# Row pairs turned beside TensorE in a graph network's polynomial, convolutions and smoothing

### What is the reference?

```python
def _L1_gnn_ref(x, edge_index, edge_weight):          # "smoothing"
    src, dst, w = _gcn_norm(edge_index, edge_weight, n)   # with self loops of weight 1
    hh = x
    for _ in range(3):
        lx = x - _spmm(x, src, dst, w, n)
        y = x - gamma * 2.0 * (1.0 - LAMBDA_AMP) * lx
        x = hh + _proximal_l21(y - hh, gamma * LAMBDA_AMP)
    return x

def _L2_gnn_ref(x, edge_index, W1, b1, W2, b2):       # "polynomial"
    norm = deg_inv_sqrt[row] * deg_inv_sqrt[col]
    coeffs = jax.nn.softmax(W2 @ h + b2)
    result = coeffs[0] * x
    tx = x
    for k in range(1, 6):
        tx = jax.ops.segment_sum(norm[:, None] * tx[col], row, num_segments=N)
        result = result + coeffs[k] * tx
    return result

def _gcn_conv(x, src, dst, W, b):                     # "convolution", twice
    h = x @ W
    agg = jax.ops.segment_sum(h[src] * norm[:, None], dst, num_segments=N)
    return agg + h * (1.0 / deg)[:, None] + b
```

### Which lines change?

The loop over passes is unrolled in `spread`, which the polynomial and the convolutions share, and SyncE loads half rows as their casts come free. The nodes' parts exist twice (`parts[k % 2]`) in the polynomial. The steps after a pass run per pair of rows, in between the casts of later rows: none during the first 6 pairs, one pair's steps for each of the next 14, two pairs' for each of the last 5. At the start of a pass TensorE takes the first 48 blocks of two rows before it needs the last pair's values. VectorE casts 13 of 25 matrices, ScalarE 12. Nodes' own values are added by a matmul with the identity in the convolutions and in smoothing. A class `Spilled` treats two spilled tiles in one turn; its table is written after the first rows, its sums are zeroed a pass ahead, and its values are fetched before TensorE comes to it after the third pair (polynomial, convolutions) or the second (smoothing, as before). In smoothing VectorE scales 2 of 10 messages, the inputs have two sets of a row each, loaded as 20 and 30 matrices, and the sums lag the look-ups by 3 chunks instead of 2. `hh`, `sums`, `rest` and the second parts share memory that others used. The sort pads one more tile.

```diff
+    def write_table(self, eng, xs):
+        eng.dma_start(self.rows.rearrange("(p b) d -> p (b d)", b=NB), xs[:].rearrange("p b d -> p (b d)"))\
+           .then_inc(self.table, 16)
+    def clear(self, pool, first):
+        if first:
+            pool.memset(self.zeros[:], 0.0).then_inc(self.cleared, 1)
+            pool.wait_ge(self.cleared, 1)
+        pool.dma_start(self.y_rows.rearrange("(p z b) c -> p z (b c)", z=self.ZB, b=YB // self.ZB),
+                       self.zeros[:].unsqueeze(1).to_broadcast([TE, self.ZB, YB // self.ZB * D])).then_inc(self.zeroed, 16)
+    def on_pool(self, pool, k, n, y_sb):
+        pool.wait_ge(self.table, 16 * k + 16)
+        pool.wait_ge(self.zeroed, 16 * k + 16)
+        with pool.Fori(0, n) as t:
+            m = k * n + t
+            pool.dma_start(self.edges[:], self.sorted_rows[bass.ds(N_SLOTS + t * (2 * TE), 2 * TE), :]
+                           .rearrange("(i p) c -> p i c", i=2)).then_inc(self.got, 16)
+            pool.wait_ge(self.got, m * 16 + 16)
+            pool.sem_inc(self.taken, 1)
+            pool.tensor_copy(self.from_at[:], self.edges[:, :, self.gather]).then_inc(self.ids, 1)
+            pool.wait_ge(self.ids, m + 1)
+            pool.sem_inc(self.taken, 1)
+            for i in range(2):
+                pool.indirect_dma_start(out=self.of_node[:, i, :], out_offset=None, in_=self.rows,
+                                        in_offset=bass.IndirectOffsetOnAxis(self.from_at[:, i:i + 1], 0))\
+                    .then_inc(self.fetched, 16)
+            pool.wait_ge(self.ready, m + 1)
+            pool.sem_inc(self.taken, 1)
+            for i in range(2):
+                pool.indirect_dma_start(out=self.y_rows, out_offset=bass.IndirectOffsetOnAxis(self.to[:, i:i + 1], 0),
+                                        in_=self.total[:, i, :], in_offset=None, compute_op=ALU.add)\
+                    .then_inc(self.added, 16)
+                pool.wait_ge(self.added, m * 32 + (16 * i + 16))
+                pool.sem_inc(self.taken, 1)
+        pool.dma_start(y_sb[:].rearrange("p b d -> p (b d)"),
+                       self.y_rows[0:N_NODES, :].rearrange("(p b) c -> p (b c)", b=NB)).then_inc(self.y_in, 16)
 ...
+    def on_vector(self, dve, k, n):
+        STEPS = 6
+        with dve.Fori(0, n) as t:
+            m = k * n + t
+            i = [0]
+            def link(ins):
+                i[0] += 1
+                ins.then_inc(self.step, 1)
+                dve.wait_ge(self.step, m * STEPS + i[0])
+            dve.wait_ge(self.got, m * 16 + 16)
+            ids = self.edges[:, :, self.scatter]
+            dve.wait_ge(self.row_ids, m + 1)
+            link(dve.tensor_tensor(self.same[:], self.ps[0:TE, 0:2 * TE].rearrange("p (i e) -> p i e", i=2),
+                                   self.edges[:, :, self.scatter:self.scatter + 1].to_broadcast([TE, 2, TE]), ALU.is_equal))
+            link(dve.tensor_tensor(self.earlier[:], self.same[:], self.before[:].unsqueeze(1).to_broadcast([TE, 2, TE]),
+                                   ALU.mult))
+            link(dve.tensor_reduce(self.seen[:], self.earlier[:], AX.X, ALU.max))
+            link(dve.scalar_tensor_tensor(self.spare[:], self.lane_col[:].to_broadcast([TE, 2]), float(N_NODES), ids,
+                                          ALU.add, ALU.subtract))
+            link(dve.tensor_tensor(self.spare[:], self.spare[:], self.seen[:], ALU.mult))
+            dve.tensor_tensor(self.to[:], self.spare[:], ids, ALU.add)
+            dve.wait_ge(self.fetched, m * 32 + 32)
+            link(dve.tensor_tensor(self.msg[:], self.of_node[:],
+                                   self.edges[:, :, self.factor:self.factor + 1].to_broadcast([TE, 2, D]), ALU.mult))
+            dve.sem_inc(self.matched, 1)
+            dve.wait_ge(self.summed, m + 1)
+            dve.tensor_copy(self.total[:].rearrange("p i d -> p (i d)"), self.ps[0:TE, 256:256 + 2 * D])\
+               .then_inc(self.ready, 1)
+            dve.wait_ge(self.ready, m + 1)
+            assert i[0] == STEPS
 ...
+def spread(nc, tag, n_passes, matrix, gather, scatter, io, sorted_rows, rows, y_rows, n_pairs,
+           ident, ident16, xs, parts, sums, y_sb, before_vector, post, n_steps, own_edges):
+    PAIRS = NB // 2
     HR = NB // 2
-    N2 = 24
-    DVE_S = 15
+    DVE_S = 13
+    SPILL_AT, LATE, TWICE = 2, 6, 20
 ...
+                def load(row, u, h):
+                    sp.dma_start(mat[u][h][:].rearrange("p s d -> p (s d)"),
+                                 matrix[row, :, h * HR:(h + 1) * HR, :].rearrange("a p s d -> (a p) (s d)"))\
+                      .then_inc(loaded[u][h], 16)
+                def pair(k, p):
+                    for u in two:
+                        for h in two:
+                            if not at_start(k, p):
+                                for by in (cast_a, cast_v):
+                                    sp.wait_ge(by, 2 * number(k, p, u) + (h + 1 - 4))
+                                    sp.sem_inc(taken, 1)
+                            load(slice(2 * p + u, 2 * p + u + 1) if isinstance(p, int) else bass.ds(2 * p + u, 1), u, h)
+                for k in range(n_passes):
+                    pair(k, 0)
+                    with sp.Fori(1, PAIRS) as p:
+                        pair(k, p)
 ...
+                def pair(k, p):
+                    for u in two:
+                        if not at_start(k, p):
+                            act.wait_ge(row_done, number(k, p, u) - 1)
+                        for h in two:
+                            act.wait_ge(loaded[u][h], k * 16 * PAIRS + 16 * p + 16)
+                            act.activation(cast[u][h][:, DVE_S:HR, :], mat[u][h][:, DVE_S:HR, :], ACT.Copy)\
+                               .then_inc(cast_a, 1)
+                for k in range(n_passes):
+                    pair(k, 0)
+                    act.wait_ge(posted, PAIRS * (k + 1))
+                    spilled.write_table(act, xs)
+                    with act.Fori(1, PAIRS) as p:
+                        pair(k, p)
 ...
+                def blocks(k, p, u, begin, end):
+                    for b in range(begin, end):
+                        if b in (0, HR):
+                            for by in (cast_a, cast_v):
+                                pe.wait_ge(by, 2 * number(k, p, u) + (b // HR + 1))
+                        if isinstance(p, int) and p == 0 and u == 0 and b % 10 == 0:
+                            pe.wait_ge(posted, PAIRS * k + min(b + 10, EARLY) // 2)
+                        last = nc.tensor.matmul(ps[u][:, 0:3 * D], cast[u][b // HR][0:NL, b % HR, :],
+                                                parts[k % 2][:, b].rearrange("p i d -> p (i d)"),
+                                                start=b == 0, stop=b == NB - 1 and not own_edges)
+                    return last
 ...
+                def first_pair(k):
+                    for u in two:
+                        if k > 0:
+                            pe.wait_ge(row_kept, number(k, 0, u) - 1)
+                        blocks(k, 0, u, 0, EARLY)
+                    pe.wait_ge(posted, PAIRS * k + PAIRS)
+                    for u in two:
+                        last = blocks(k, 0, u, EARLY, NB)
+                        if own_edges:
+                            last = own(k, 0, u)
+                        last.then_inc(row_done, 1)
+                for k in range(n_passes):
+                    first_pair(k)
+                    with pe.Fori(1, SPILL_AT + 1) as p:
+                        pair(k, p)
+                    spilled.on_tensor(pe, k, n)
+                    with pe.Fori(SPILL_AT + 1, PAIRS) as p:
+                        pair(k, p)
 ...
+                def steps(k, p):
+                    at = PAIRS * sum(n_steps(j) for j in range(k)) + n_steps(k) * p
+                    i = [0]
+                    def link(ins):
+                        i[0] += 1
+                        ins.then_inc(step, 1)
+                        dve.wait_ge(step, at + i[0])
+                    dve.wait_ge(row_kept, number(k, p, 1) + 1)
+                    yield from post(dve, link, k, p)
+                    assert i[0] == n_steps(k)
+                    dve.sem_inc(posted, 1)
+                def cast_half(k, p, u, h):
+                    dve.wait_ge(loaded[u][h], k * 16 * PAIRS + 16 * p + 16)
+                    dve.tensor_copy(cast[u][h][:, 0:DVE_S, :], mat[u][h][:, 0:DVE_S, :]).then_inc(cast_v, 1)
+                def pair(k, p, by_row, at_once, ahead):
+                    for u in two:
+                        dve.wait_ge(row_done, number(k, p, u) + 1)
+                        dve.tensor_reduce(one_row(sums, p, u), ps[u][0:NL, 0:3 * D].rearrange("p (i d) -> p d i", i=3),
+                                          AX.X, ALU.add).then_inc(row_kept, 1)
+                        for h in two:
+                            if not isinstance(p, int) or p < PAIRS - 1:
+                                cast_half(k, p + 1, u, h)
```

(155 more changed lines are left out.)

583 lines of the change are left out of this document (219 added, 364 removed).

### Where does the old version spend its time?

One profiled execution on the slowest core, in us unless ns is written; L12 is line 12 of the kernel. 1 busy time (PEld: TensorE's weight loads), 2 busy tenths in 40 slices (PEclk: granted clock), 3 DMA queues, 4 the chain that ended last, 5 costly groups with the idle time before them and its releaser, 6 DMA issues. The chain is left out here.

```text
span 8619.2 us, 280713 instructions
## 1 busy us (share of the span) xinstructions
PE 6966.2 (81%) x98149; PEld 5903.7 (68%) x98174; DVE 5906.5 (69%) x15840; ACT 4550.4 (53%) x14713; POOL 2850.0 (33%) x2937
## 2 busy tenths in 40 slices
PE   0299999999999899999956886877867787875876
PEld 0155555555555699999956776877867777875866
DVE  1277676766777699898966886886885555555555
ACT  0222222222222499999956997987974444433443
POOL 0078888888888655454530000000000000000000
PEclk9999999999999999999978998999988898987978
DMA  9222222222222377777747887887965454542534
GB/s 385 89 57 61 59 59 60 58 61 58 60 59 59 110 233 232 225 231 223 232 141 232 285 281 244 286 280 253 290 208 167 164 171 157 179 156 90 182 126 134
DMA packets 781195, 1429.84 MB, mean 166 GB/s; under 512 B 294298, under 2 KB 361580, under 8 KB 776696
## 3 DMA queue, kind: packets, MB, share of 16 engines
q1 hardware_dynamic: 571720, 967.63, 36.0%
q10 hardware_dynamic: 116928, 381.29, 12.8%
q0 software_dynamic: 92048, 74.42, 4.4%
HBM read 987.87 MB, written 433.30 MB: 165 GB/s over the span
## 5 line engine op out<-in xcount | busy, mean ns | idle before, releaser
L243 POOL DMA_INDIRECT sorted_rows<-sort_rows,sort_row_at x1600 | 1989.5, 1243 | 518.4 <-issue 507.1
L1458 ACT ACTIVATE smooth_msg<-smooth_ps_l,smooth_w_rows 128x64 f32<-128x64 f32 x7500 | 1592.1, 404 | 229.0 <-PE smooth_ps_l L1522 215.4
L272 ACT ACTIVATE sort_count<-sort_ps_c 50x50 bf16<-50x50 f32 x1600 | 331.2, 207 | 1995.4 <-PE sort_ps_c L304 1559.0
L1216 PE MATMUL poly_ps<-parts,poly_cast 125*128 125x192 bf16 x12500 | 1088.5, 252 | 201.9 <-DVEq L1295 106.3
L1216 PEld LDWEIGHTS poly_ps<-parts,poly_cast 125*128 125x128 bf16 x12500 | 1071.6, 100 | 218.6 <-issue 135.4
L1182 ACT ACTIVATE poly_cast<-poly_mat 128x1280 bf16<-128x1280 uint8 x500 | 609.3, 1262 | 767.9 <-PE poly_ps L1216 520.0
L1522 PE MATMUL smooth_ps_l<-parts,smooth_src 125*128 125x64 bf16 x22500 | 798.5, 194 | 260.5 <-DMA smooth_src<-src_rows 163.7
L1522 PEld LDWEIGHTS smooth_ps_l<-parts,smooth_src 125*128 125x128 bf16 x22500 | 717.7, 99 | 298.0 <-ACT smooth_msg L1458 110.9
L314 PE MATMUL sort_ps_m<-sort_w,sort_hidden 128*125 128x64 f32 x3200 | 879.3, 430 | 0.0
L1536 PE MATMUL smooth_ps_s<-smooth_msg,smooth_hot 128*128 128x64 bf16 x7500 | 760.3, 194 | 143.7 <-DVE smooth_last_part L1670 119.0
L300 PEld LDWEIGHTS sort_ps_r<-sort_count,sort_hot_dt 50*125 50x125 bf16 x1600 | 283.0, 177 | 847.2 <-issue 643.8
(11 more groups left out here) (312 smaller groups left out, 14702.1 us busy)
## 6 DMA issues: line engine op xcount, KB each, us to landing
smooth_src<-src_rows SPq DMA_DIRECT2D x750, 320.0 KB, 4.3
smooth_hot<-hot_rows SPq DMA_DIRECT2D x750, 320.0 KB, 4.7
poly_mat<-counts_t ACTq DMA_DIRECT2D x504, 400.0 KB, 3.6
sorted_rows<-zeros ACTq DMA_DIRECT2D x100, 875.0 KB, 13.2
graph_edges<-sorted_rows SPq DMA_DIRECT2D x125, 700.0 KB
conv_mat<-counts ACTq DMA_DIRECT2D x208, 400.0 KB, 3.6
hot_rows<-graph_hot SPq DMA_DIRECT2D x125, 640.0 KB, 3.4
src_rows<-graph_hot_t SPq DMA_DIRECT2D x125, 640.0 KB, 3.7
```

The source lines that it names most:

```text
L243: pool.indirect_dma_start(out=sorted_rows, out_offset=bass.IndirectOffsetOnAxis(row_at[u][:, j:j + 1], 0), in_=rows[u][:, j, :], in_offset ...
L1216: last = nc.tensor.matmul(ps[u][:, 0:3 * D], cast[u][h][0:NL, s, :], parts[:, b].rearrange("p i d -> p (i d)"), start=b == 0, stop=b == NB ...
L1458: last = act.activation(at[:, s, :], ps_l[g % 2][h][:, i * D:(i + 1) * D], ACT.Copy, scale=w_rows[:, u, c * CHUNK + s:c * CHUNK + s + 1])
```

### How fast was the old version?

| | |
|---|---|
| median of 3 runs | 8615.32 us (8604.67 to 8617.83) |
| profiled execution, its own time | 8620.85 us |
| span in the profile | 8619.2 us |
| PE (TensorE) busy | 6966.2 us, 81% |
| DVE (VectorE) busy | 5906.5 us, 69% |
| ACT (ScalarE) busy | 4550.4 us, 53% |
| POOL (GpSimd) busy | 2850.0 us, 33% |
| mean granted TensorE clock | 0.944 |
| first to last zeroing of the spill table in smoothing (two passes) | 4547.8 to 5802.9 us |
| the same in the polynomial (four passes) | 6485.1 to 7591.9 us |
| the same in the convolutions | 7969.6 and 8308.7 us |

### Faster or slower?

The kernel now needs 5.3% less time.

The median fell from 8612.14 us (8604.67 to 8617.83, 4 runs) to 8153.97 us (8145.88 to 8170.19, 4 runs): 458 us less, ratio 0.9471, 95% interval 0.9453 to 0.9489.

The account below looks back on a forecast made before the run. The prediction took TensorE to pace the polynomial's rows and ScalarE to be busiest in smoothing, with sorting and graph building unchanged: 8615 - 300 (polynomial) - 90 (convolutions) - 50 (smoothing) = 8175 us, range 8085 to 8285.

Parts of the forecast that it names:

- 300 us in the polynomial: Polynomial: passes of about 215 us instead of 277, so 5 x 60 = 300 us gone.
- 90 in the convolutions: Both convolutions: each loses the middle pause and whole-array tail, 40 to 50 us each, 90 us in all.
- 50 in smoothing: Smoothing: 50 us for three passes, not more, from moved scalings, two-row buffering and shorter spill pauses.
- a pass comes to about 215 us: Polynomial: with the turn off TensorE's path and the spilled pair early, a pass takes about 215 us instead of 277.
- 4 to 5 us a pass: Polynomial before the change: TensorE waits some 4 to 5 us a pass for casts.
- 6.8 us a pair, under TensorE's 8.4: Polynomial: VectorE's row pair costs 0.71 sums + 4.0 casts + 2.1 steps = 6.8 us, under TensorE's 100 matmuls, 8.4 us.
- the pause in the middle and the whole-array tail: Convolutions: losing the spilled tiles' middle pause and the whole-array steps at the end saves 40 to 50 us each.
- VectorE then has 11.6 us a row, at 95% use near 612 us a pass: Smoothing: with 2 of 10 scalings VectorE needs 11.6 us a row, 582 us a pass against 627; 612 at 95% use.
- buffering two rows: Smoothing: buffering two rows of inputs and handing over 2 of 10 scalings remove the DMA and ScalarE limits; no separate size.
- pay for them too: Polynomial: TensorE's clock, 0.89 over the passes against 0.98 between pauses, also pays for the pauses; no separate size.
- The other side: Slower case, chance 0.03: crowded VectorE makes smoothing rows 13.5 us, polynomial and convolution rows 5.3 us; about 8765 us.

### Why the prediction came out right, and where its terms were off

The forecast was 8175 us (8085 to 8285) from 8615; 8154 was measured. Three terms made it: 300 us in the polynomial, 90 in the convolutions, 50 in smoothing. In the profiled executions the stages gave 226, 88 and 148, and 14 more came ahead of smoothing, where the forecast said that the time would stay. The polynomial's term was 74 us too large and smoothing's 98 too small; the total is close by luck, because the two errors cancelled.

**The main cause.** The time went because TensorE waits less: for the next pass, for the spilled edges and for inputs. In the polynomial its waits fell from 283 to 100 us: the turn between passes from 106.3 to 15.8, the pause for spilled tiles from 81.6 to 20.1, late casts by ScalarE from 68.1 to 40.2. Putting the whole-array turn back alone made the kernel 80 us slower. In smoothing its wait for inputs fell from 163.7 to 16.2 us over the whole stage and its spill pause from 50.9 to 12.5; loading the inputs only three chunks ahead again made the kernel 78 us slower, and letting the sums follow the look-ups by two chunks instead of three 46 us slower. Fetching the spilled edges' values only when TensorE asks for them, in all ten passes, cost 42 us.

**The polynomial, "a pass comes to about 215 us".** The mechanism was right, the size was off: passes take 229 to 235 us, 232 in the mean. Of the 17 us, 6 are matmuls: 84 ns each was taken from a stretch of pure rows, while over a pass TensorE is busy for 216 us, 86 ns each, at a granted clock of 0.97, near its 2.4 GHz level. The other 11 are waits, for which 5 us were allowed and which come to 16 us a pass: 4 for the spilled pair, 4 at the turn, 8 for late casts. Late casts had been read too small from the start: the forecast gave them "4 to 5 us a pass", but before the change TensorE waited 68.1 us for ScalarE's casts, 13.6 us a pass, and 4.8 is the longest single wait; what was left of them was put at nothing. The turn did not vanish, since "6.8 us a pair, under TensorE's 8.4" left out the last five pairs, where VectorE does two pairs' steps in each. There its row takes from 6781.57 to 6786.17, 4.6 us, which is longer than TensorE's 4.1, and the steps of the pair before the last end 7.5 us into the next pass, at 6790.62, while TensorE stands from block 40 of the first row on:

```profile
6781.57 0.36 DVE L1431 TENSOR_REDUCE sums_rest<-poly_ps 125x64 f32<-125x192 f32 x1 [0.15 <-DVE parts L1950]
...
6786.17 0.36 DVE L1431 TENSOR_REDUCE sums_rest<-poly_ps 125x64 f32<-125x192 f32 x1 [0.15 <-DVE parts L1950]
...
6790.33 0.29 DVE L1950 TENSOR_TENSOR parts<-poly_left,parts 125x128 bf16<-125x128 f32 x1
```

**The convolutions, 90 us.** The number was right, 87.5 in the profile, the reasons only in part. The forecast named the pause in the middle and the whole-array tail. Those gave 53 us: TensorE's pause for spilled edges fell from 32.4 to 7.9 us, its wait between the two convolutions from 19.9 to 5.8, and the time from the last row's sum to the norm from 18.6 to 4.2. Another 26 us came from casts, for which TensorE waited 75.8 us before and 49.4 after and which the forecast did not name here; some 8 us have no name.

**Smoothing, "VectorE then has 11.6 us a row, at 95% use near 612 us a pass".** This step failed, in two ways. First, the floor was too high: it added mean durations, but VectorE's instructions overlap. In the kernel after, an operation of 0.82 us starts at 4801.71, and the next one follows 0.74 us later, at 4802.45:

```profile
4801.71 0.82 DVE L1789 TENSOR_TENSOR smooth_rest<-smooth_msg 128x640 f32<-128x640 f32 x1
4802.45 0.28 DVE L1775 TENSOR_TENSOR smooth_msg<-smooth_ps_v,smooth_w_rows 128x128 f32<-128x128 f32 x1
4802.65 0.22 DVE L1761 CAST sums_rest<-smooth_left 125x128 f32 x1
4802.90 0.83 DVE L1799 TENSOR_TENSOR smooth_last_part<-smooth_rest 128x640 bf16<-128x640 f32 x1
```

The Trainium skill, page "VectorE: DVE Perf Modes", section "The DRAIN you can't avoid", says that the next operation waits until the pipe is empty, but that one that is not held starts earlier. The trace agrees with the latter, with 0.74 us from start to start at 0.82 us of duration.

From 4660 to 5040 us the last parts of 173 chunks, 34.6 rows of five chunks, were made: 10.98 us a row, less than the supposed floor of 11.6. In a stretch without pauses before the change 192 took 450 us, 11.72 us a row (VectorE making last parts, after and before):

```profile
4660.00:5040.00 380.00, 142.28 (x173) 1.00 0.82 298
4640.00:5090.00 450.00, 158.50 (x192) 0.99 0.88 284
```

Over 150 rows the 0.74 us between the two are 111 us, and with the 38 us of the spill pauses that is the stage's 148. Second, the scalings moved from ScalarE to VectorE were not what freed the stage. With all scalings back on ScalarE the kernel took 8156 us against 8154, although ScalarE was then busy for 1469 of 1590 us of smoothing, 92%. What the forecast said of buffering two rows, that late inputs would go, was the right part and was given no price of its own.

**The clock.** The forecast let the lower clock, 0.89 over the passes against 0.98 between pauses, "pay for them too". It paid little. The granted clock over a pass rose to 0.97, a step of 9%, but the polynomial's matmuls were busy for 1073.7 us instead of 1088.5, 1.4% less; most of what the average gained was therefore not time in which matmuls ran. Nor does a shorter pause spare the dip behind it. At a granted clock of 1.00, the 2.4 GHz level, 194 matmuls took 16.17 us, 83 ns each. Behind the pause of 27.3 us, with the turn put back, the next 100 took 10.58 us at a granted clock of 0.78, 2.2 us more than at 83 ns. Behind the pause of 3.96 us that is left in the changed kernel the next 60 took 6.72 us at 0.75, 1.7 us more. The Trainium skill, page "TensorE: Matmul & The Clock Gate", section "Wait — 56ns, not 53.3ns?", gives a matmul of N columns N / 2.4 GHz + 2.5 ns once the clock is up; for 192 columns that is an estimate of 82.5 ns, and the trace agrees with 83.

**The other side.** The way to a slower kernel, rows of smoothing at 13.5 us and of the polynomial at 5.3 us by a crowded VectorE, did not come about: rows of smoothing took 10.98 us, and VectorE's row in the polynomial took 4.6 us where it was most crowded, in the last ten rows of a pass.

What stays open:

- In smoothing the single reversals (77 and 51 us of the stage) and the spill pause (38 us) add up to 18 us more than the 148 that the stage gained. So they depend on one another, or something else in the change costs 18 us; the three identity matmuls a row that add the nodes' own values, and the larger loads, were not tried apart. The waits agree that something came back: idle time of TensorE without a named releaser rose by 55 us.
- In the polynomial only the turn and the early fetch were put back. That two spilled tiles are now treated in one turn, that VectorE casts 13 of 25 matrices instead of 15, and that loads come by half rows rest on the lists of waits alone. Nothing was put back in the convolutions alone.
- The 14 us ahead of smoothing lie beside a row of the sort: GpSimd's 1600 indirect writes were busy for 1989.5 us before and for 1975.2 after, and for 1973.5 to 1976.6 in the six kernels with one or two things put back. Why each write became 9 ns shorter no run shows, and there is one trace of the kernel before.

### What carries over to other kernels?

Ask first where TensorE waits and list those waits by stage; here 183 of the polynomial's 226 us stand in that list, and all waits of smoothing shrank by 151 us for a gain of 148. An engine that is busy for 87% of a stage is not thereby shown to be its limit: handing a fifth of its main work to another engine gained nothing, while taking back two or three chunks of the loads' lead cost 78 us. When work is folded in beside rows, check the densest rows, not the mean: the steps left for the end of a pass made VectorE's row longer than TensorE's there, and gave back 4 us of each turn and 8 us of late casts in all.

### What did the runs show of the hardware that was not expected?

- VectorE's mean durations may not be added to a floor: in smoothing they give 11.6 us a row, while rows took 10.98 us, with VectorE busy for 357.12 of the 380 us, 10.3 us a row.
- Two engines can trade a sixth of their work without any effect on the time: ScalarE busy 1246 or 1469 us of 1590, VectorE 1418 or 1304, and the kernel takes 8154 or 8156 us.
- Fewer, larger loads at about the same lead went with longer waits for inputs (the lag of the sums differed too, two chunks and three): 320 KB each stood beside 143.1 us of TensorE's waits for inputs, 640 and 960 KB at a lead of about three chunks beside 218.6 us.
- A pause of 3.96 us was followed by matmuls as slow as one of 27.28 us: 60 in 6.72 us, 1.7 us more than at the 83 ns each of an undisturbed stretch, and 100 in 10.58 us, 2.2 us more.
